# Reordering VectorE's work in a three-layer tanh MLP stage: bias add ahead of the output statistics, input statistics last

## The diff under test

VectorE's instructions in this stage stay the same; their order in the queue changes. In each turn of the loop the order was: input statistics of i+2, output statistics of i-3, bias add of i-2, scaling of i+2. Now it is: scaling of i+1, bias add of i-2, output statistics of i-3, input statistics of i+2. The waits inside the functions are unchanged.

```diff
--- before.py
+++ after.py
@@ -525,16 +525,15 @@
                 stats(0)
                 scale(0)
                 stats(1)
-                scale(1)
                 for i in range(NB + 4):
+                    if i + 1 < NB:
+                        scale(i + 1)
+                    if 0 <= i - 2 < NB:
+                        biased(i - 2)
+                    if 0 <= i - 3 < NB - 1:
+                        y_stats(i - 3)
                     if i + 2 < NB:
                         stats(i + 2)
-                    if 0 <= i - 3 < NB - 1:
-                        y_stats(i - 3)
-                    if 0 <= i - 2 < NB:
-                        biased(i - 2)
-                    if i + 2 < NB:
-                        scale(i + 2)
                     if i == NB - 2:
                         lead_stats(nc, dve, c, seam, link)
                     if i == NB:
```

## The program it belongs to

```python
def _L0_ffn_ref(x, weight, aux_weight1, aux_weight2, bias):
    h = jnp.einsum('btc,cd->btd', x, weight)
    h = jnp.einsum('btc,cd->btd', h, aux_weight1)
    h = jnp.einsum('btc,cd->btd', h, aux_weight2)
    return jnp.tanh(h + bias)
...
x = x + _layernorm(_L0_ffn_ref(_layernorm(x, axis=-1), L0_ffn_weight, ...), axis=-1)
```

## The kernel as it stood

| | |
|---|---|
| median of 3 runs | 4803.64 us (4786.53 to 4804.06) |
| profiled execution, its own time | 4786.53 us |
| its span in the trace | 4784.8 us |
| busy share: PE, DVE, ACT, POOL | 83%, 53%, 41%, 42% |
| mean granted TensorE clock | 0.922 |
| first input statistics to last residual add of the stage | 925.8 to 1050.0 us |
| in 918 to 1032 us: mlp_pA, mlp_pB, mlp_pY matmuls busy | 30.5, 29.7, 24.2 us |
| in 918 to 1032 us: TensorE idle ahead of the transposes, for `mlp_xn` | 24.4 us, 3 times |

### Profiler output for the unedited kernel

How to read it: one execution, slowest core, us unless ns; L and a number is a source line. 1 busy time by engine, 2 the same in 40 slices (tenths; PEclk the granted TensorE clock), 3 DMA queues, 4 the chain that set the end, 5 groups by cost and what they waited for, 6 DMA issues and landing times. The chain is left out here.

```text
span 4784.8 us, 65513 instructions
## 1 busy us (share of the span) xinstructions
PE 3993.1 (83%) x23554; PEld 2766.1 (58%) x23554; DVE 2516.6 (53%) x4443; ACT 1960.4 (41%) x3583; POOL 2032.6 (42%) x2041
## 2 busy tenths in 40 slices
PE   5598789679999952994899879878888888799995
PEld 2476376446676732992455445456666666555663
DVE  4352572235555557224777722278888887312223
ACT  3313412233333320222666522277888887112222
POOL 4434033322222211663233211178999998232223
PEclk9798889789999976996999989989999999799997
DMA  4551072220000052994455311111111111722224
GB/s 131 181 163 32 26 211 56 68 89 5 18 10 19 5 188 73 297 277 130 128 167 154 107 56 44 38 43 46 50 49 50 51 47 50 255 94 40 46 46 128
DMA packets 311556, 438.67 MB, mean 92 GB/s; under 512 B 69078, under 2 KB 225558, under 8 KB 307110
## 3 DMA queue, kind: packets, MB, share of 16 engines
q1 hardware_dynamic: 288726, 404.13, 27.5%
q0 software_dynamic: 22512, 30.36, 3.4%
HBM read 304.36 MB, written 130.03 MB: 91 GB/s over the span
## 5 line engine op out<-in xcount | busy, mean ns | idle before, releaser
L3492 POOL TENSOR_TENSOR mamba_hC<-mamba_h_t,mamba_cb 128x512 f32<-128x512 f32 x512 | 673.4, 1342 | 72.8 <-DVE mamba_h_t L3013 68.4
L3013 DVE TENSOR_TENSOR_SCAN mamba_h_t<-mamba_dA,mamba_pB 128x512 f32<-128x512 f32 x512 | 597.0, 1207 | 118.3 <-PE mamba_pB L3383 52.1
L3383 PE MATMUL mamba_pB<-ident,mamba_dBT 128*128 128x128 f32 x2048 | 326.9, 283 | 54.7 <-DVE mamba_h_t L3013 49.0
L3185 ACT ACTIVATE mamba_dA<-mamba_delta,mamba_a_neg 128x512 f32<-128x512 f32 x512 | 356.6, 713 | 11.8 <-DVE mamba_h_t L3013 11.0
L3383 PEld LDWEIGHTS mamba_pB<-ident,mamba_dBT 128*128 128x128 f32 x2048 | 238.4, 144 | 190.7 <-issue 105.7
L3392 PE MATMUL mamba_pY<-ident,mamba_hC 128*128 128x128 f32 x2048 | 318.8, 279 | 16.5 <-POOL mamba_hC L3492 14.2
L1876 POOL TENSOR_SCALAR mqa_prob<-mqa_prob,mqa_rinv 128x128 f32<-128x128 f32 (+3 forms) x256 | 136.2, 532 | 425.4 <-DVE mqa_rinv L1652 424.4
L3176 ACT ACTIVATE mamba_dBT<-mamba_eT,mamba_b_t 128x512 f32<-128x512 f32 x384 | 273.8, 713 | 0.1
L2309 DVE TENSOR_REDUCE mha_nmax<-mha_pM 128x1 f32<-128x384 f32 (+3 forms) x352 | 216.2, 636 | 105.1 <-PE mha_pM L2600 102.0
L1470 POOL DMA_INDIRECT top_sum<-top_y,top_xg x71 | 110.3, 1554 | 355.6 <-ACT top_y L1278 345.5
L3392 PEld LDWEIGHTS mamba_pY<-ident,mamba_hC 128*128 128x128 f32 x2048 | 245.5, 144 | 27.4 <-POOL mamba_hC L3492 26.6
(11 more groups left out here) (603 smaller groups left out, 9290.9 us busy)
## 6 DMA issues: line engine op xcount, KB each, us to landing
expert_w<-in_L_ffn_W SPq DMA_DIRECT2D x48, 1024.0 KB
delta_shared<-delta_w SPq DMA_DIRECT2D x64, 576.0 KB, 4.7
mamba_cb<-mamba_c SPq DMA_DIRECT2D x128, 256.0 KB, 3.1
mha_qkT<-mha_parts_d SPq DMA_DIRECT2D x96, 256.0 KB, 4.9
delta_w<-delta_wst SPq DMA_DIRECT2D x32, 576.0 KB, 2.8
expert_w<-in_L_ffn_W SPq DMA_DIRECT2D x48, 256.0 KB
top_w<-in_L_ffn_w SPq DMA_DIRECT2D x24, 512.0 KB, 10.2
top_slots<-top_y SPq DMA_DIRECT2D x1, 9159.0 KB, 42.1
```

The costliest lines, as they stand in the source:

```text
L3013: nc.vector.tensor_tensor_scan(h_t[:, n % RH, :], dA[:, n % RA, :], pB[n % 2][:, :], 0.0, ALU.mult, ALU.add).then_inc(z["scan_ready"], 1)
L3185: nc.scalar.activation(dA[:, n % RA, :], delta[:, a % 2, ct, :], ACT.Exp, scale=a_neg[:, ct, s:s + 1])\
L3383: last = nc.tensor.transpose(pB[n % 2][:, tok(t)], dBT[:, r % RS, t, ct * P:(ct + 1) * P], c.ident[:, :])
L3492: nc.gpsimd.tensor_tensor(hC[:, n % RO, :], h_t[:, n % RH, :], cb[:, r % RC, :], ALU.mult)\
```

## Expected

It took TensorE to bound the stage's steady part. About 10 us net idle, 4 us clock, 11 us tail and about 4 us for the next rows' load sum to 25 to 29 us: 4830 us, range 4808 to 4842.

## Timing with the edit

Run time went up by 0.64%.

The changed kernel takes 4830.98 us (4825.57 to 4845.48), the kernel before 4795.09 us over the runs made beside it. These are medians of six executions each. The ratio is 1.0064 with a 95% interval of 1.0046 to 1.0082, which is 31 us (22 to 39); it counts all 26 executions of the changed kernel, whose median is 4826 us. The profiled execution took 4833.41 us with a span of 4831.7 us.

A forecast was written before the change was run, and what follows sets the result against it.

The forecast's parts named there:

- The chain to the transposes: Steady turns: about 7.8 us from the third layer's product end to the transposes, against 3.4; TensorE idles about 10 us net.
- The clock term: Steady turns: after TensorE idles, transposes and a product run at a lower clock, near 1.8 us longer; two more give 4 us.
- The load of the next stage's rows: Stage's end: the load of the next stage's first rows waits for the same longer chain, about 4 us more.
- The tail: Stage's end: output statistics come behind the bias add, which waits for a store needing them; 5.4 us per batch, 11 for two.
- The way to the other side: Batches 6 and 7: rows whole earlier pay back stalls, tail overlaps, time stays near 4806 us; within 0.5% had chance 0.37.

## Looking back

### Why the prediction was right

The forecast was 4830 us, slower by 25 to 29 us; the median is 4830.98 us and the loss 31 us (22 to 39). That the time was met to 1 us is in part luck: the time then known of the kernel before was 4803.64 us, the median of three executions, while six gave 4795.09, and all 26 executions of the changed kernel have a median of 4826. The loss is the better measure, and it lies 2 us above the sum. The main cause is that the new order puts the output statistics of one batch and the input statistics of another between a bias add and the next scaling, so that the transposes start 7.8 us behind a first-layer product instead of 3.4, and that at the end it puts the output statistics behind the bias add, so that the last bias adds come 12.2 and 12.4 us apart instead of 9.3 and 7.2. The stage then takes 155.6 us instead of 124.2; 3.3 us of that difference lie ahead of the first bias add and are not of the change: that part took 36.67 us before and 39.98 in the changed kernel's profile, but another kernel with the changed order up to there took 36.98, and another with the order of before took 39.84. The other 28.1 us divide in two nearly equal parts, one in the four turns from the first bias add to the fifth (below, the steady turns) and one behind them (the tail and the load of the next stage's rows). With the new order in turns 0 to 5 of the loop alone, which covers the steady turns, the kernel took 16 us more (ratio 1.0033, 1.0011 to 1.0055) and its stage 14.3; with it from turn 6 on alone, 17 us more (1.0035, 1.0022 to 1.0049) and 14.7.

Step by step:

- **The chain to the transposes was sized right.** It was summed to 7.8 us from the start of a first-layer product to the transposes, against 3.4 before, with TensorE idle for about 4.4 us in each of three turns and 2.6 us in one. The changed kernel's timeline shows 7.76 us, and 4.16, 4.17, 4.17 and 2.46 us. Against the 1.35 and 3.70 us that TensorE idled before, this is 9.9 us net; about 10 were forecast.
- **The clock term was right in kind and nearly in size.** 4 us were put down for two more turns at a lower clock, at 1.8 us each by the one such turn of the kernel before. Three turns of the changed kernel had it, where before there was one. With TensorE kept busy in its idle time, by transposes of the identity matrix, the granted clock stayed at 1.00 and the four steady turns took 60.6 us instead of 65.6, so that the three are worth 4.9 us, or 1.7 each, and two more are 3.3. The Trainium skill, in "TensorE: Matmul & The Clock Gate", Part 1, says that the clock is gated by how busy the array has been, between 1.2 and 2.4 GHz; this case agrees, as the same turn had 0.90 of the full clock with the idle time in it and 1.00 with the same time filled.
- **The load of the next stage's rows was sized right.** It was said to wait for the same longer chain, for about 4 us; the stretch up to the statistics of these rows grew from 10.03 to 14.35 us.
- **The tail, from the statistics of the next stage's rows to the last residual add, came out right as a sum, 10.2 us against 11, but not by the sum's terms.** The forecast took the 4.2 us by which the output statistics had stood ahead of the bias add and 1.2 for the bias add, twice. But of the 4.2 us the statistics are 1.8 and the wait for a store 2.35, and the statistics had run while VectorE would have waited for that store anyway. In the traces the two distances between the last three bias adds grew by 2.8 and 5.2 us (9.34 to 12.16, 7.16 to 12.37), the way from the last bias add to the last residual add by 3.8, since that batch's statistics now come after it, and 1.7 us were won where the first of the three bias adds no longer stood behind output statistics. "5.4 per batch, for two batches" was a count that does not describe this; that its sum came within 1 us is luck.
- **The way to the other side did not come about.** It was that bias add and output statistics, freed from standing behind the late loads of x, would pay back the stalls. They were freed: 16.6 us of VectorE's waits for these loads fell to none. But it was idle time of VectorE, and TensorE had lost only 5.05 us to it. With turns 0 to 5 alone changed, the part behind the fifth bias add took 35.8 us, as before (35.6): the later waits for stores and loads took up nothing.

One thing was not foreseen: the two halves of the reordering do not add up. With only the input statistics moved behind the bias add, the steady turns took 6.3 us longer; with only the bias add moved ahead of the output statistics, 3.3; with both, 13.7. What covers the chain is the 3.4 us from the start of a first-layer product to the transposes. The late input statistics alone use this up: they leave 2.5 us of TensorE idle per turn, with the clock full in three of four. The output statistics' 1.7 us then come on top in full. From the one kernel to the other TensorE's idle time ahead of the transposes grew from 10.8 to 15.0 us, and two more turns ran at the lower clock, for 3.3 us: together 7.4.

That a queue executes in its written order is what the whole effect stands on. In the changed kernel VectorE idled 8.07 us ahead of the bias add at 978.96 us and did not take the output statistics behind it first, though ScalarE had finished their input 10.4 us earlier:

```profile
967.48 1.06 ACT L568 ACTIVATE mlp_yn<-mlp_yn 128x1024 f32<-128x1024 f32 x1
```

The Trainium skill, in "PSUM — Partial Sum Buffer", Engine vs sequencer instructions, says that the queues of ScalarE, VectorE and GpSimd are strict first in, first out; this trace agrees for VectorE.

### What to carry to other kernels

An instruction whose input is ready early belongs ahead of the wait that the engine will stand in anyway; put behind it, its whole duration goes into the chain, here 3.3 us (1.8 for the input statistics and 1.5 for the wait for GpSimd) that had cost nothing before, when VectorE still idled 5.06 us between them and the bias add. Sum the chain from the event that releases the engine to the event that the bottleneck needs, and compare it with the work that covers it: up to that length the order cost nothing here, beyond it every microsecond counted in every turn, and those that the clock took came with it. Then ask which stores and loads start later by the order: with the bias add alone moved, a load that came later cost more than the chain did. Look at the last turns by themselves, since there the two output buffers set the pace (two bias adds waited 9.2 and 8.2 us for a store; a kernel with more buffers was not run), and what stands behind the wait for a store lies in series with the next store.

### What was unexpected of the hardware

The opening of the stage took 36.7 to 37.0 us in three profiles and 39.8 to 40.0 in four. The difference is that of two products: the first took 5.1 to 5.4 us or 6.5 to 6.7, the third 3.7 or 5.4, the latter with a granted clock of 1.00 in the three profiles and 0.68 to 0.69 in the four, each time behind the same 2.2 us of idle time. Kernels with the same order up to there fell on both sides. A difference of 3 us between two single profiles can thus be of no meaning, even where it lies in the stage that was changed. The Trainium skill, in "TensorE: Matmul & The Clock Gate", What's actually happening, says that how many matmuls run slow at a start varies from run to run; these two groups agree, in 3 us for one stage. Why a profile falls into one group or the other stays open.
